# GpSimd's order at a block's end: the second half's down sums ahead of three of the four sums of signs

**Profiler page.** How to read it: one execution, slowest core, us unless ns; L and a number is a source line. 1 busy time by engine, 2 the same in 40 slices (tenths; PEclk the granted TensorE clock), 3 DMA queues, 4 the chain that set the end, 5 groups by cost and what they waited for, 6 DMA issues and landing times.

```text
span 1668.1 us, 26658 instructions; the slowest of 8 cores (1662.8 to 1668.1 us)
## 1 busy us (share of the span) xinstructions
PE 1626.0 (97%) x7966; PEld 752.7 (45%) x7978; DVE 955.3 (57%) x1368; ACT 871.6 (52%) x1179; POOL 794.9 (48%) x522
## 2 busy tenths in 40 slices
PE   5999999999999999999999999999999999999997
PEld 2444545544444444444444444444444444444443
DVE  2766666648874674366347446634744663474367
ACT  1366666634446535644653664466366446536633
POOL 2011111110028974865876486577658658753700
PEclk9999999999999999999999999999999999999999
DMA  9688788862347737844963684486368348636714
GB/s 292 191 230 236 227 224 209 207 173 73 115 151 212 217 94 171 238 130 127 252 195 95 192 239 116 127 248 194 99 195 231 119 128 250 200 99 182 227 42 161
DMA packets 80202, 296.49 MB, mean 178 GB/s; under 512 B 9152, under 2 KB 9280, under 8 KB 79168
## 3 DMA queue, kind: packets, MB, share of 16 engines
q1 hardware_dynamic: 77760, 285.35, 60.0%
q0 software_dynamic: 2304, 9.44, 1.8%
HBM read 286.37 MB, written 8.39 MB: 177 GB/s over the span
## 4 chain that ended last, share of the span: by engine, by line
PE 91%; DMA 4%; issue 2%; DVE 1%; ACT 1%; POOL 0%; ACTq 0%; DVEq 0%; SPq 0%; POOLq 0%
PE PS L840 41%; PE PS L927 20%; PE PS L687 14%; PE PS L780 7%; PE PS L920 3%; DMA XS<-xt 2%; PE PS L911 2%; DMA STG<-fu 2%; PE PS L714 1%; DMA STG<-wg 1%; DMA STG<-fg 1%; POOL XS L540 0%; PE PS L791 0%; PE PS L639 0%; PE PS L641 0%
## 5 line engine op out<-in xcount | busy, mean ns | idle before, releaser
L1401 DVE SCALAR_TENSOR_TENSOR X<-PS,RSD,X 128x512 f32<-128x512 f32 x336 | 241.9, 748 | 110.8 <-PE PS L927 104.3
L1717 ACT ACTIVATE A<-STG 128x1024 fp8e4<-128x1024 f32 x252 | 265.7, 1056 | 72.1 <-PE PS L840 34.5
L840 PE MATMUL PS<-XQ,S 128*128 128x512 f16 x992 | 234.3, 379 | 3.0 <-DVE PS L1474 1.8
L840 PE MATMUL PS<-XQ,A 128*128 128x512 f16 x976 | 230.6, 379 | 0.0
L840 PE MATMUL PS<-BT,A 128*128 128x512 f16 x976 | 229.3, 379 | 0.0
L557 POOL TENSOR_TENSOR S<-A,A 128x1024 fp8e4<-128x1024 fp8e4 x61 | 123.2, 2020 | 170.7 <-ACT A L1717 170.6
L564 POOL TENSOR_TENSOR A<-A,A 128x1024 fp8e4<-128x1024 fp8e4 x61 | 122.4, 2007 | 69.1 <-ACT A L1717 69.1
L840 PEld LDWEIGHTS PS<-XQ,S 128*128 128x128 fp8e4 x992 | 96.8, 98 | 120.9 <-issue 4.8
L840 PEld LDWEIGHTS PS<-BT,A 128*128 128x128 fp8e4 x976 | 95.5, 98 | 115.2
L840 PEld LDWEIGHTS PS<-XQ,A 128*128 128x128 fp8e4 x976 | 95.5, 98 | 115.2
L1343 DVE SCALAR_TENSOR_TENSOR P<-PS,P 128x512 f16<-128x512 f32 x128 | 87.1, 690 | 99.3 <-PE PS L840 90.4
(11 more groups left out here) (163 smaller groups left out, 2352.3 us busy)
## 6 DMA issues: line engine op xcount, KB each, us to landing
STG<-fg SPq DMA_DIRECT2D x128, 512.0 KB, 5.2
STG<-fu SPq DMA_DIRECT2D x128, 512.0 KB, 5.7
STG<-fd SPq DMA_DIRECT2D x122, 512.0 KB, 5.7
STG<-wo SPq DMA_DIRECT2D x32, 512.0 KB, 6.4
STG<-wf SPq DMA_DIRECT2D x30, 512.0 KB, 6.4
STG<-wi SPq DMA_DIRECT2D x30, 512.0 KB, 5.4
STG<-wg SPq DMA_DIRECT2D x30, 512.0 KB, 6.8
XS<-xt POOLq DMA_DIRECT2D x16, 576.0 KB, 25.3
```

The lines of the kernel that those rows point to most:

```text
L840: mm = tensor.matmul(bank(into), tile(weights, c), moving[:, :, c, :], start=(first and c == 0), stop=(c == 7), skip_group_check=True)
L1401: return vector.scalar_tensor_tensor(x2_part(t, o), bank(from_bank), RSD[:, t:t + 1], x2_part(t, o), ALU.mult, ALU.add)
L1717: scalar.activation(dst, STG[load % SLOTS][:], AF.Sign, saturate=False).then_inc(s_free, 1)
```

**Old kernel.**

| | before |
|---|---|
| time, median of 3 | 1666.43 us |
| profiled execution | 1669.6 us, span 1668.1 us |
| TensorE busy | 1626.0 us (97%) |
| VectorE busy | 955.3 us (57%) |
| ScalarE busy | 871.6 us (52%) |
| GpSimd busy | 794.9 us (48%) |
| chain that ended last | TensorE 91%, DMA 4% |
| end of set 5 in the trace (first block) | 555 to 590 us |
| round 3 of its down product, first product that wants second-half sums | 607.57 us |

**Reference program.**

```python
x = _layernorm(x + attn(x))
xq = activation_quant(rms_norm(x))
g = silu(xq @ sign(W_g).T)          # 2048 -> 8192
u = xq @ sign(W_u).T                # 2048 -> 8192
x = _layernorm(x + (g * u) @ sign(W_d).T)   # 8192 -> 2048
```

**Patch.** In every block but the last, for the set `8b+6`, GpSimd forms one sum of signs (`s3`), waits for the row sums, forms the second half's down sums, and then the other three sums of signs. Before, it formed all four sums of signs first. In block 0 the down sums of group 0 stood ahead of the wait and now stand behind it with the other three groups; in the later blocks group 0 stays where it was, after set `8b+3`.

```diff
-            def sums(i):
+            for i in range(NW):
+                b, s = i // NB, i % NB
                 s3(i)
+                if s == 6 and b < LAST:
+
+                    gpsimd.wait_ge(v_ps4, 4 * b + 4)
+                    for j in range(min(b, 1), 4):
+                        down_sums(b, j, 1)
                 s1(i)
                 s2(i)
                 s4(i)
-
-            for i in range(NW):
-                sums(i)
-                b, s = i // NB, i % NB
                 if 2 <= i <= 5:
                     down_sums(0, i - 2, 0)
-                if i == 6:
-                    down_sums(0, 0, 1)
-                    gpsimd.wait_ge(v_ps4, 4)
-                    for j in range(1, 4):
-                        down_sums(0, j, 1)
                 if s == 7 and b + 1 < LAST:
                     for j in range(3):
                         down_sums(b + 1, j, 0)
@@
                 if s == 3:
                     down_sums(b, 0, 1)
-                if s == 6:
-
-                    gpsimd.wait_ge(v_ps4, 4 * b + 4)
-                    for j in range(1, 4):
-                        down_sums(b, j, 1)
```

**After the run.** The edit hardly moved the run time (-0.31%).

The kernel after takes 1661.46 us, the one before, run beside it, 1666.37 us (medians of nine each). The ratio is 0.9969, with a 95% interval of 0.9959 to 0.9978: 0.31% faster, or 3.7 to 6.8 us. The prediction was 1661.4 us, in a range of 1659.8 to 1664.2 us. Medians here are over all executions and ratios leave disturbed ones out, so the two can differ slightly.

What follows compares the result with a forecast made beforehand. TensorE was taken to bound the kernel; two waits (4.0 us) plus most of 1.75 us of clock loss gave 5.7 us at most, taken as 5.0: from 1666.4 to 1661.4 us, range 1659.8 to 1664.2 us.

Steps and rivals of the forecast that it cites:

- The main cause: End of set 5, block 0: VectorE's row sums take 2.05 us while GpSimd works, 0.42 us once it stands still.
- the later blocks bring nothing: Later blocks: the new order has nothing to win; from 700 us on TensorE waits 1.8 us in all, for ScalarE.
- The two waits: End of set 5, block 0: TensorE's waits ahead of p3 (1.76 us) and d2 (2.23 us) both go, 4.0 us.
- eleven row sums: End of set 5, block 0: VectorE's eleven row sums would then take about 0.4 us each.
- The clock term: Same stretch: granted clock 0.95 over 35 us loses about 1.75 us of full speed; most comes back without the waits.
- The room that was left: Block 0, round 3: down sums end near 601 us, third operation kind wanted at 607.6 less 5.7; some 3 us left.
- The three delayed sums of signs: Set 6, block 0: s1, s2 and s4 end near 607 us and are wanted only after the down product.
- The rival, that the late group 0 would make TensorE wait and eat the gain: Block 0, round 3 waits: 1666.4 or 1667.5 us; chances 0.19 for within 0.2%, 0.03 for slower by over 0.2%.

**Why the prediction was right, and where its sum was loose.**

**The main cause.** In block 0 the old order let GpSimd work beside VectorE's row sums (the sums of product rows that the down product wants), which stretched them from about 0.42 to as much as 2.1 us each. VectorE was then late with the addition ahead of `p3`, the last product of its set on TensorE, and with the product ahead of `d2`, the second product of the first down round. TensorE, which bounds the kernel, waited 1.76 and 2.23 us. The new order has GpSimd stand still there. With it the stretch from the start of `p7`, some 7 us ahead of `p3`, to that `d2` fell from 13.81 to 9.49 us. With GpSimd kept busy in the same place by five subtractions that nobody needs, it was 13.63 us again, and the kernel took 0.9997 (0.9988 to 1.0007) of the time before: no gain left.

**That the later blocks bring nothing** was right. With the new order in them alone the ratio was 0.9996 (0.9986 to 1.0007); with it in block 0 alone it was 0.9964 (0.9950 to 0.9979), the whole gain. The old trace shows why. The old order stretches row sums in the later blocks too, but only the first of each: to 2.03 us in five blocks and 1.67 us in one. In the block after block 0 GpSimd starts `s3` at 717.97 us, 12.0 us before `p3` starts (in block 0 at 569.02 us, 7.6 us before `p3` could have started but for its wait, 578.38 - 1.76 = 576.62 us). It has no group 0 of the down sums behind the sums of signs, so it is done at 727.5 us. The timeline of the kernel before, a block later:

```profile
725.48 2.00 POOL L576 TENSOR_TENSOR S<-A,S 128x1024 fp8e4<-128x1024 fp8e4 x1 [0.20 <-POOL S L569]
725.74 2.03 DVE L1369 TENSOR_TENSOR SP<-P 128x512 f16<-128x512 f16 x1
...
727.87 0.43 DVE L1383 TENSOR_TENSOR SP<-SP,P 128x512 f16<-128x512 f16 x1
728.40 0.42 DVE L1388 TENSOR_TENSOR SP<-P,SP 128x512 f16<-128x512 f16 x1
728.74 0.69 DVE L1474 TENSOR_TENSOR PS<-PS,R 128x512 f32<-128x512 f32 x1
...
729.97 1.89 PE L840 MATMUL PS<-XQ,S 128*128 128x512 f16 x8
```

The addition ends at 729.43 us, half a microsecond before `p3` wants it. With the new order in the later blocks alone VectorE's busy time did fall, from 956.7 to 947.6 us as a mean of eight cores, and the kernel's time did not move: what VectorE saved there, nobody waited for.

**The two waits, summed to 4.0 us**, were right in cause and nearly in size: the stretch shrank by 4.3 us. The other 0.3 us is overlap: without a wait a product starts 0.16 or 0.17 us before the profile's end of the one ahead of it (`p3` at 579.00 us, the end ahead at 575.55 + 3.62 = 579.17 us), and that was lost at both waits. With only group 0 of the down sums moved behind the wait for the row sums, the stretch shrank by 2.15 us and the first wait stayed whole (1.77 us), as the place of group 0 in the old timeline, behind the sums of signs, said. The prediction counted eleven row sums; there are twelve, eight of them ahead of that `d2`. This changes nothing in the sum.

**The clock term was read from one core and is worth less on most.** The prediction read the granted clock of 0.95 on the slowest core, put the loss at 1.75 us, expected most of it back, and took 1.0 us for it in its 5.0. On that core the dip is real: from that `d2` to the start of the fourth down product behind it (`d5` of the first round) it is 590.30 - 585.09 = 5.21 us before and 586.93 - 583.32 = 3.61 us after, so it cost 1.6 us. But it does not follow the two waits each time. Of the 24 cores profiled with both waits (the kernel before, the new order in the later blocks alone, GpSimd kept busy) 8 have a granted clock of 0.94 from 569 to 600 us, and 16 have 1.00 with the same waits. Of the 24 cores in which one or both of the waits are gone (the kernel after, the new order in block 0 alone, group 0 alone moved) none has the dip. So the term is worth up to 1.6 us on a core that has it and nothing on most, 0.5 us as a mean over the 24. That the predicted 1661.4 us lies so near the measured 1661.46 us is in part luck: the measured gain of 4.9 us has an interval of 3.7 to 6.8 us, which 4.3 us alone satisfies.

**The room that was left**, some 3 us by the forecast, was there, but the forecast's own figures don't give it. They have the four groups end near 601 us and the first use at 607.6 - 5.7 = 601.9 us, 0.9 us apart. What TensorE wants first is the second of the last group's four operations, which ends 2.3 us before the group does (601.46 against 603.76 us in the kernel after), and the first use came at 604.20 us: 2.7 us of room. The three delayed sums of signs started at 603.72 us with no wait of TensorE behind them. The rival, that the late group 0 would make TensorE wait and eat the gain, did not come true.

**Left open.** The profiled spans differ by more than the timed medians, 1668.1 to 1660.3 us. A part is scattered waits of TensorE for ScalarE or for `s3` after 600 us: 2.0 us a core before, 0.4 us after, each a mean over eight cores of one profile. They were also lower where nothing was gained, 1.2 us with the later blocks alone changed and 1.3 us with GpSimd kept busy, so they are not credited to the change. What sets them is not shown. And no run moved the three sums of signs by themselves.

**What to carry to other kernels.**

When an instruction of VectorE has two lengths in a trace, look at what GpSimd does in those microseconds before doubting VectorE's own work: TensorE waited for GpSimd itself only 0.37 us in that stretch, ahead of `p7`, and yet GpSimd's work cost it 4 us, because it lengthened VectorE instructions that TensorE did wait for. Place GpSimd's work that is wanted late outside the stretch in which VectorE runs SBUF-only instructions with TensorE waiting for what follows them; an idle GpSimd there is the gain. And check a clock dip on all cores before putting a price on it.

**What the runs showed of the hardware.**

**VectorE's two-input sums in SBUF end behind GpSimd's instruction, however short they are themselves.** A row sum beside GpSimd ends about 0.28 us after the GpSimd instruction that was running ends, however long that is:

| row sum starts, takes | GpSimd's instruction starts, takes | sum's end minus GpSimd's end |
|---|---|---|
| 573.37, 2.05 (before) | 573.13, 2.01 | 0.28 us |
| 578.95, 1.15 (before) | 578.72, 1.10 | 0.28 us |
| 581.43, 1.14 (before) | 581.19, 1.10 | 0.28 us |
| 580.73, 2.04 (GpSimd kept busy) | last of five, ends 582.50 | 0.27 us |

GpSimd's lines for the first two rows, and the sum of the second, in the kernel before:

```profile
573.13 2.01 POOL L569 TENSOR_TENSOR S<-A,A 128x1024 fp8e4<-128x1024 fp8e4 x1
...
578.72 1.10 POOL L598 TENSOR_TENSOR WD<-WD,WD 128x512 fp8e4<-128x512 fp8e4 x1
578.95 1.15 DVE L1369 TENSOR_TENSOR SP<-P 128x512 f16<-128x512 f16 x1
```

So a sum is stretched to 2.05 us beside an instruction of 2.01 us and to 1.15 us beside one of 1.10 us: the cost follows the length of GpSimd's instruction, not the size of the sum. The Trainium skill, page "SBUF — State Buffer", section "SBUF: two separate sides", says that VectorE's instructions with two SBUF inputs and GpSimd's that read SBUF take turns on a shared pair of ports, which is "an exclusive lock, not a bandwidth split", held for a whole instruction. The trace agrees, with the 0.28 us above.

**Instructions with an operand in PSUM were spared.** The addition of a PSUM bank and an SBUF tile took 0.69 us beside GpSimd and 0.70 us with GpSimd still, and the product with the gate 0.69 us in both. The lost time came only through the row sums queued ahead of them. The same section has such turn-taking for VectorE's instructions with two SBUF inputs (and for those in its 2-port modes); these two have one input in PSUM, and the trace agrees.

**GpSimd is stretched too, a little.** The down sums' instructions take 1.09 or 1.10 us by themselves, and two of the four of group 0 took 1.27 us beside the row sums in the kernel before, at 577.30 and 579.78 us. The other two, at 578.72 and 581.19 us, took 1.10 us.

**The clock falls to half for some products.** On the core of the page of before, the four matmuls that start at 587.53 us hold TensorE until 589.23 us, 1.70 us; the same four take 0.86 us in the kernel after (585.05 to 585.91 us). The granted clock from 587 to 589 us is 0.50 (the third figure from the end; behind it stand the DMA share and GB/s):

```profile
587.00:589.00 2.00, 2.00 (x6) 0.76 (x5) 1.31 (x3) 0.00 (x0) 1.49 (x2) 0.50 0.06 12
```

That is the lower of the two levels, 1.2 in place of 2.4 GHz. It followed the waits of 1.76 and 2.23 us: the four matmuls right behind the second wait still ran at 1.00 (585.00 to 585.90 us), from 586.40 to 589.00 us it is 0.50, and from 589.50 us 1.00 again. With the same waits it came on 8 of 24 cores only.
